# Selection products of older groups moved ahead of the newest group's sums, and the first weight splits moved ahead of group 1's

### What does this kernel compute?

```python
msgs = feat[src]
neigh = jax.ops.segment_sum(msgs, dst, num_segments=feat.shape[0])
rst = (1.0 + eps[0]) * feat + neigh
h = jnp.maximum(rst @ W1 + b1, 0.0)
h = h @ W2 + b2
return h + feat
# and around it: x = _layernorm(x + layer(x, ...))
```

### Which lines change?

`level2` is split in two. `choose_old` makes the products of all groups but the newest, and the steps call it ahead of the `quads` of the newest group; `choose_new` makes the last two products where `level2` stood. In `step_1` the `quads` of the loop move from ahead of `hidden_T(T, 1)` to behind it; in the first `step_1` they move to behind the first 16 products of layer 1. The splitting of the weights is reordered: pieces 2 to 6 ahead of group 1's sums (before: 2 and 3), and pieces 4 to 6 use the two banks `hp` in turn as scratch in place of the one bank `y`. In the last round's `step_2` the three parts of a group's `quads` are spread among layer 1's products. The number of products, gathers and copies is the same.

```diff
         def cut_room(q, h):
-            return hp[h][:, :] if q < TC else y[:, :]
+            return hp[h][:, :] if q < WPIECES - 1 else y[:, :]
 
         def halves_before(q, h):
-            if q < TC:
+            if q < WPIECES - 1:
                 return 2 * (q - 1) + h + 1 if q > 0 else 0
-            return 2 * q + h
+            return 2 * q + h if h > 0 else 0
 
...
                 h_hi(T, 0)
+                h_hi(T, 1)
                 sums_hi(4 * m + 2, 2, None if type(m) is int and m == 0 else 3 * m)
-                h_hi(T, 1)
                 rst_hi(T + 1)
...
             sums_hi(0, 0, None)
-            for q in range(2, 4):
+            for q in range(2, WPIECES - 1):
                 cut_weights(q)
...
             rst_hi(0)
-            for q in range(4, WPIECES):
-                cut_weights(q)
-
-            step_1(0, 0)
+            cut_weights(WPIECES - 1)
+
+            sums_hi(2, 2, None)
+            h_hi(0, 0)
+            h_hi(0, 1)
+            rst_hi(1)
             step_2(0, 1)
...
                 first = type(T) is int and T == 0
-                if not first:
+                if first:
+                    sums_lo(2, 2)
+                else:
                     residuals(T - 1, 2, m - 1)
...
                 add_bias(T, 1)
-                sums_lo(4 * m + 2, 2)
                 h_lo(T, 1)
...
                 one_hots(4 * m + 4, 0)
+                if not first:
+                    sums_lo(4 * m + 2, 2)
                 make_rst(T + 1, 1, m)
...
                 h_lo(T, 0)
-                sums_lo(4 * m + 3, 3)
-                add_bias(T, 1)
+                if type(m) is int and m == ROUNDS:
+                    add_bias(T, 1)
+                    sums_lo(4 * m + 3, 3)
+                else:
+                    sums_lo(4 * m + 3, 3)
+                    add_bias(T, 1)
                 h_lo(T, 1)
...
             sums_lo(0, 0)
-            for q in range(2, 4):
+            for q in range(2, WPIECES - 1):
                 cut_weights(q)
...
             rst_lo(0)
+            cut_weights(WPIECES - 1)
             double_x(0, 0)
-            for q in range(4, WPIECES):
-                cut_weights(q)
 
...
 
-            def quads(t, i, odd, lap):
+            def each_quad(t, i, odd, lap):
                 if not (type(t) is int and t == 0):
...
                     mm.then_inc(s_quad, 1)
-
-            def level2(T, f, groups):
-                pe.wait_ge(s_sel, T + 1)
-                if not (type(T) is int and T == 0):
-                    pe.wait_ge(s_rst, T)
-                pe.wait_ge(s_slo, groups[-1][0] + 1)
-                for g, (t, k) in enumerate(groups):
+                    yield
+
+            def quads(t, i, odd, lap):
+                take(each_quad(t, i, odd, lap), DEEP + 1)
+
+            def choose(T, f, groups, first, last):
+                for g in range(first, last):
                     i = ring_of[f, len(groups) - 1 - g]
...
                                        start=(g + s == 0), stop=(g == len(groups) - 1 and s == 1))
-                mm.then_inc(s_acc2, 1)
+                return mm
+
+            def choose_old(T, f, groups):
+                pe.wait_ge(s_sel, T + 1)
+                if not (type(T) is int and T == 0):
+                    pe.wait_ge(s_rst, T)
+                pe.wait_ge(s_slo, groups[-2][0] + 1)
+                choose(T, f, groups, 0, len(groups) - 1)
+
+            def choose_new(T, f, groups):
+                pe.wait_ge(s_slo, groups[-1][0] + 1)
+                choose(T, f, groups, len(groups) - 1, len(groups)).then_inc(s_acc2, 1)
 
...
                 if first:
-                    pe.wait_ge(s_wlo, 2 * TC)
+                    pe.wait_ge(s_wlo, 2 * (WPIECES - 1))
                 for h in range(HALVES):
...
                 hidden_T(T, 1)
+                choose_old(T + 1, 0, groups_of(m, 0))
                 take(two, 2)
...
                 take(two, 6)
-                level2(T + 1, 0, groups_of(m, 0))
-                take(two, 6)
+                choose_new(T + 1, 0, groups_of(m, 0))
+                take(two, 5)
                 rst_T(T + 1)
-                take(two, 6)
+                take(two, 7)
 
...
                 take(one, 16)
+                if type(T) is int and T == 0:
+                    quads(2, 2, 0, 1)
                 hidden_T(T, 0)
-                take(one, 8)
-                quads(4 * m + 2, 2, 0, 2 * m + 1)
-                hidden_T(T, 1)
-                take(two, 8)
-                level2(T + 1, 1, groups_of(m, 1))
-                take(two, 8)
-                rst_T(T + 1)
-                take(two, 8)
-
-            def step_2(m, T):
-                one, two = layer1(T), layer2(T)
-                take(one, 16)
-                hidden_T(T, 0)
-                quads(4 * m + 3, 3, 1, 2 * m + 1)
                 take(one, 8)
...
                 hidden_T(T, 1)
+                choose_old(T + 1, 1, groups_of(m, 1))
+                take(two, 2)
+                if not (type(T) is int and T == 0):
+                    quads(4 * m + 2, 2, 0, 2 * m + 1)
                 take(two, 6)
+                choose_new(T + 1, 1, groups_of(m, 1))
+                take(two, 5)
+                rst_T(T + 1)
+                take(two, 7)
+
+            def step_2(m, T):
+                one, two = layer1(T), layer2(T)
+                if type(m) is int and m == ROUNDS:
+                    group = each_quad(4 * m + 3, 3, 1, 2 * m + 1)
+                    take(one, 8)
+                    take(group, 1)
+                    take(one, 8)
+                    hidden_T(T, 0)
+                    take(group, 1)
+                    take(one, 8)
+                    take(group, 2)
+                else:
+                    take(one, 16)
+                    hidden_T(T, 0)
+                    quads(4 * m + 3, 3, 1, 2 * m + 1)
+                    take(one, 8)
+                take(two, 4)
+                hidden_T(T, 1)
+                take(two, 4)
+                choose_old(T + 1, 2, groups_of(m, 2))
+                take(two, 2)
                 if type(m) is int and m == ROUNDS:
...
                 take(two, 6)
-                level2(T + 1, 2, groups_of(m, 2))
+                choose_new(T + 1, 2, groups_of(m, 2))
                 take(two, 4)
...
             quads(1, 1, 1, 0)
-            level2(0, 0, groups_of(0, 0)[1:])
+            choose_old(0, 0, groups_of(0, 0)[1:])
+            choose_new(0, 0, groups_of(0, 0)[1:])
             rst_T(0)
...
             take(one, 8)
+            choose_old(T + 1, 0, groups_of(m + 1, 0))
             quads(PART + 1, 1, 1, PART // 2)
             hidden_T(T, 1)
-            take(two, 8)
-            level2(T + 1, 0, groups_of(m + 1, 0))
             take(two, 6)
+            choose_new(T + 1, 0, groups_of(m + 1, 0))
+            take(two, 5)
             rst_T(T + 1)
-            take(two, 10)
+            take(two, 13)
 
...
                 n = rows_of(T)
```

### Where does the old version spend its time?

One profiled execution on the slowest core, in us unless ns is written; L12 is line 12 of the kernel. 1 busy time (PEld: TensorE's weight loads), 2 busy tenths in 40 slices (PEclk: granted clock), 3 DMA queues, 4 the chain that ended last, 5 costly groups with the idle time before them and its releaser, 6 DMA issues.

```text
span 1021.0 us, 13790 instructions
## 1 busy us (share of the span) xinstructions
PE 924.9 (91%) x4807; PEld 592.0 (58%) x4807; DVE 441.6 (43%) x911; ACT 196.9 (19%) x343; POOL 741.0 (73%) x789
## 2 busy tenths in 40 slices
PE   3479999899898999989899898989989898998997
PEld 1156666566565655656565565656657564665756
DVE  5344544434343543434354343434444343444444
ACT  2332111112121211211121121211211121121121
POOL 6767777777777777777777777777777777777740
PEclk9589999989999998999999999989999999999999
DMA  8967778778777877777777777777877787787750
GB/s 309 318 190 239 244 232 249 233 230 241 232 239 229 242 239 231 239 231 241 230 240 241 229 241 228 243 231 230 252 229 237 230 245 230 229 252 230 230 170 19
DMA packets 80844, 236.68 MB, mean 232 GB/s; under 512 B 14792, under 2 KB 16590, under 8 KB 80824
## 3 DMA queue, kind: packets, MB, share of 16 engines
q0 software_dynamic: 62560, 205.05, 67.6%
q1 hardware_dynamic: 17844, 31.30, 8.4%
q10 hardware_dynamic: 420, 0.11, 0.1%
HBM read 223.59 MB, written 12.80 MB: 232 GB/s over the span
## 4 chain that ended last, share of the span: by engine, by line
POOL 57%; PE 19%; issue 19%; DMA 2%; ACT 1%; DVE 1%; ACTq 0%; POOLq 0%; DVEq 0%
POOL raw L368 57%; PE hp L1008 7%; PE y L1025 5%; PE acc L959 3%; PE acc L971 2%; DMA raw<-in_x_dram,idx_all 2%; PE turned L994 1%; PE turned L984 1%; DVE rstT_lo L637 0%; ACT rstT_hi L458 0%; ACT y L445 0%; ACT w_hi L438 0%; PE y L1120 0%; DVE w_lo L591 0%; PE hp L1120 0%
## 5 line engine op out<-in xcount | busy, mean ns | idle before, releaser
L368 POOL DMA_INDIRECT raw<-in_x_dram,idx_all x780 | 738.2, 946 | 242.0 <-issue 235.8
L959 PE MATMUL acc<-raw,onehot 128*32 128x512 f32 x1564 | 197.1, 629 | 56.1 <-DMA raw<-in_x_dram,idx_all 53.4
L1008 PE MATMUL hp<-w_hi,rstT_hi 128*128 128x512 f32 (+1 forms) x392 | 159.2, 406 | 13.1 <-DVE rstT_lo L637 11.8
L1025 PE MATMUL y<-w_lo,hT_hi 128*128 128x512 f32 x384 | 161.9, 422 | 0.0
L1008 PE MATMUL hp<-w_hi,rstT_lo 128*128 128x512 f32 (+1 forms) x392 | 160.9, 410 | 0.0
L1025 PE MATMUL y<-w_hi,hT_hi 128*128 128x512 f32 x384 | 160.9, 419 | 0.0
L1025 PE MATMUL y<-w_hi,hT_lo 128*128 128x512 f32 x384 | 157.3, 410 | 0.0
L1008 PE MATMUL hp<-w_lo,rstT_hi 128*128 128x512 f32 (+1 forms) x392 | 156.1, 398 | 0.0
L959 PEld LDWEIGHTS acc<-raw,onehot 128*32 128x32 f32 x1564 | 43.3, 112 | 164.8 <-issue 93.1
L620 DVE TENSOR_TENSOR sums_lo<-acc,sums_hi 128x512 fp32r<-128x512 f32 x66 | 45.7, 692 | 192.7 <-ACT sums_hi L451 192.7
L660 DVE SCALAR_TENSOR_TENSOR hT_lo<-turned,hT_hi 128x512 fp32r<-128x512 f32 (+1 forms) x98 | 67.4, 688 | 111.8 <-ACT hT_hi L465 111.8
(11 more groups left out here) (110 smaller groups left out, 677.1 us busy)
## 6 DMA issues: line engine op xcount, KB each, us to landing
raw<-in_x_dram,idx_all POOLq DMA_INDIRECT x780, 3.7
xt<-in_x_dram SPq DMA_DIRECT2D x48, 256.0 KB, 3.8
out_dram<-z SPq DMA_DIRECT2D x48, 256.0 KB, 3.6
stage<-in_L_gnn_W_dram SPq DMA_DIRECT2D x6, 512.0 KB, 11.1
hb<-in_L_gnn_W_dram SPq DMA_DIRECT2D x1, 512.0 KB, 4.7
z<-in_L_gnn_W_dram SPq DMA_DIRECT2D x1, 512.0 KB, 6.6
b1b<-in_L_gnn_b_dram SPq DMA_DIRECT2D x1, 512.0 KB, 10.3
stage<-in_dst_dram SPq DMA_DIRECT2D x1, 387.0 KB
```

What stands on the lines that cost most here:

```text
L368: pool.indirect_dma_start(out=raw[:, at, b, :], out_offset=None, in_=table[:, :], in_offset=bass.IndirectOffsetOnAxis(ap=idx_all[:, s:s + ...
L959: mm = pe.matmul(acc[b * QN:(b + 1) * QN, :], onehot[:, i, k, :], raw[:, at, b, :], start=(j == 0), stop=(j == max(n for n in range(DEEP) ...
L1008: mm = pe.matmul(hp[h][0:n, :], rstT[b][:, c, 0:n], w1[a][:, c, h * D:(h + 1) * D], start=(c == 0 and a + b == 0), stop=(c == TC - 1 and a ...
L1025: mm = pe.matmul(y[0:n, :], hT[a][:, j, 0:n], w2[b][:, j, :], start=(j == 0 and a + b == 0), stop=(j == HC - 1 and a == 1))
```

### How long did it take before?

| what | value |
|---|---|
| time, median of 3 runs | 1021.72 us (1021.12 to 1023.06) |
| the profiled execution's own time | 1023.08 us |
| its span | 1021.0 us |
| TensorE busy in products (PE) | 924.9 us, 91% |
| GpSimd busy (POOL) | 741.0 us, 73% |
| VectorE busy (DVE) | 441.6 us, 43% |
| ScalarE busy (ACT) | 196.9 us, 19% |
| chain that ended last | POOL 57%, PE 19%, issue 19%, DMA 2% |
| gathers (L368) | 780 issues, 946 ns busy each, 3.7 us to landing |
| GpSimd's idle time ahead of a gather, by releaser | issue 235.8 us in 774 pieces of at most 0.3; TensorE's sums (L959) 6.2 us in 6 pieces, the longest 2.6 |
| TensorE's waits for gathers (at L959) | 53.4 us in 19 waits, the longest 5.2 |
| TensorE's waits for `rstT_lo` (at L1008) | 11.8 us in 17 waits, the longest 1.5 |

### What did the forecast say?

The prediction took GpSimd's gathers, one every 1.25 us, to set the pace, with TensorE waiting for them. Its terms, -2.35 for the hold-up and -0.93 for the selection products, summed to -3.3 us: 1018.4 us, range 1016.2 to 1020.6.

### What happened to the run time?

The edit hardly moved the run time (-0.27%).

| | before | changed |
|---|---|---|
| time, median of 13 runs each, side by side | 1022.41 us | 1019.89 us |
| lowest to highest | 1021.12 to 1024.11 us | 1018.63 to 1021.83 us |
| ratio, 95% interval | | 0.9973 (0.9965 to 0.9982) |
| span of the profiled execution | 1021.0 us | 1017.8 us |
| GpSimd's longest idle time ahead of a gather, for TensorE | 2.6 us | 0.3 us |

The account below looks back on a forecast made before the run.

Parts of the forecast that it names:

- one gather is no longer held up ahead of the rounds: GpSimd ahead of the rounds: a gather idles 0.30 instead of 2.65 us, so all later gathers come 2.35 us earlier.
- group 2's sums, moved ahead of a transposition: TensorE ahead of the rounds: with these sums before the transposition that waits 6.39 us for VectorE, the hold-up goes.
- The four selection products: TensorE behind its last wait for a gather: four products of two older groups leave the remaining work, worth 0.93 us.
- moving quads inside the other steps: TensorE in the other steps: moving quads and selection products inside them keeps its work the same.
- The last round's hold-up of a gather: GpSimd in the last round: this second hold-up goes as well, but lies off the path, behind TensorE's last wait.
- The feared growth of the slow stretch: TensorE after its wait: some 20 more products at 0.63 instead of 0.39 us, 4.8 us more, giving 1023 us.
- the wait for a gather grows by 0.9 us: TensorE's wait of 3.48 us for a gather was said to grow by about 0.9 us, leaving its clock uncertain.
- its own terms of -2.35, -0.93 and 0: Earlier gathers -2.35 us, four selection products behind the last wait -0.93 us, moves inside the other steps no change.

Follow-up runs that it names:

- the new start alone: Kernel before plus weight pieces 2 to 6 ahead of group 1's sums, group 2's quads behind 16 layer 1 products: 0.9985, 1021.21 us; with filling products 1021.61 us.
- the old start: Weights and group 2's quads placed as before: kernel before with filling products, 1023.78 us; changed kernel with only its start put back, ratio 0.9987, 1020.78 us.

### Why the prediction came out as it did

The forecast was 1018.4 us and faster by 3.3; measured were 1019.89 us and faster by 2.8 (ratio 0.9973, interval 0.9965 to 0.9982).

- **The main cause: one gather is no longer held up ahead of the rounds.** GpSimd issues a gather every 1.25 us from start to end, so what one gather loses, all later ones lose. Before, one idled 2.65 us instead of 0.30 at 66.89 us, since the sums that free its buffer came late; afterwards none does. The 121st gather then started 2.24 us earlier, the 761st 2.50, and TensorE's last wait for a gather ended 2.72 us earlier, at 922.35 us. With products filling TensorE's waits, the kernel with the new start alone took 1021.61 us and that with the old start 1023.78: 2.17 us (about 1.6 to 2.9, an estimate from the times of both), beside the 2.35 that the trace of the kernel before gave.
- **What took it away was broader than forecast.** The forecast named group 2's sums, moved ahead of a transposition. Moving three weight pieces into VectorE's idle time was enough: with that alone, group 2's sums started at 57.06 instead of 65.06 us and no gather was held up there. And with the old start, splitting `level2` (the older groups' selection products made first, the newest group's later) left only 0.72 of the 2.35 us, because it acts ahead of the rounds as well.
- **The four selection products that the split takes from behind TensorE's last wait** were put at 0.93 us. There, six selection products took 1.76 us before, and the two that are left take 0.46, 1.30 less. Six layer 2 products took 0.70 less and the eight quads (the products that add a group's gathered rows up) 0.86 more, as the slow products stood elsewhere; so the stretch from the end of the wait to the next tile's layer 1 fell by 1.14 us. Over all rounds it fell by 1.39, from 8.75 us on average (13 rounds) to 7.36 (14 rounds), and the shortest fell by 1.00, from 7.38 to 6.38. The forecast was low because products there often run at TensorE's lower level, at 0.43 us from start to start instead of 0.23: in the last round the granted clock was 0.53 from 926 to 929 us in the kernel before, 0.50 from 922.3 to 924.2 us in the changed one, and 1.00 ahead of either wait.
- **The step that failed: that moving quads inside the other steps keeps TensorE's work the same.** In two of the last round's steps it did (34.03 and 34.09 us together). The spread quads of the third step cost 0.58 us: it took 19.48 us instead of 18.90, and 18.87 with the quads in one piece again. Three parts of the quads take 0.99 + 1.00 + 1.00 us apart and 2.71 together, layer 1's 24 products 6.01 instead of 5.80, and four layer 2 products behind the last part 1.12 instead of 0.93; the rest of the step is 0.10 shorter. In the time this could not be seen (ratio 0.9974 without the spread, 0.9973 with it).
- **The last round's hold-up of a gather costs nothing**, as forecast: without the spread it was back with 2.38 us, at the same time.
- **The feared growth of the slow stretch did not come.** That the wait for a gather grows by 0.9 us was forecast without a row for it. TensorE's last wait was 2.96 us long, not 3.48 + 0.9; its waits for gathers rose only from 53.4 to 54.9 us in sum, and those above 1 us in the rounds were 3.22 us long on average before and 3.10 afterwards. A single execution can still end on a long one: without the spread the last wait was 4.02 us, and the stretch behind it 8.45 instead of 7.53. Behind the changed kernel's last wait a product of layer 2 took 0.63 us at first and 0.39 later. Filling the waits with products raised the mean granted clock from 0.96 to 0.983 and 0.986, and the stretch behind the filler took 7.21 and 7.23 us. The Trainium skill, "TensorE: Matmul & The Clock Gate", Part 1, says that "the default state is throttled, and activity releases the throttle". The trace agrees: from 120 to 910 us the granted clock was 0.97 in the kernel before and 1.00 with the filler.

In the two traces -2.72 us came up to the last wait's end, -1.14 in the stretch behind it, +0.58 from the spread and +0.08 in the rest, -3.2 in all. That the forecast of -3.3 fits this sum so well is partly luck: beside its own terms of -2.35, -0.93 and 0 it missed by -0.37 (of which 0.23 are one gather that landed sooner), -0.21, +0.58 and +0.08, which nearly cancel. The time over all runs fell by 2.8 us, interval 1.8 to 3.6.

What stays open: with the new start alone, or the moved weights alone, the time fell by 1.5 us only (ratio 0.9985 for each, interval 0.9976 to 0.9993). Each interval still holds 2.35 us, but the two runs together speak for less: 1.0 to 2.0 us, an estimate from the spread of all their times. In both traces the last stretch was among the longest, 9.82 and 9.77 us against 8.67 before, and that accounts for it in these executions. Whether it does in all their runs was not seen; over all rounds the stretch was as long as before (8.87 and 8.77 us on average against 8.75). No run has the split without some of the gain at the start, so what the split gives by itself is read from the traces and not shown in the time.

### What carries over to other kernels?

Where one engine issues at a fixed pace from start to end, look through its timeline for the few places where it was held up: a hold-up at the start delays everything that follows (here 2.35 us, of which the runs gave back 1.5 to 2.2), and one after the last wait for that engine cost nothing here. Ahead of such a place, fill an engine's idle time with work that others wait for later. Products that can be made ahead of the last wait shorten the stretch behind it (here four products, by 1.0 to 1.4 us), while cutting work into pieces between products of another shape cost about 0.3 us at each cut.

### What did the runs show of the hardware?

The same stretch of TensorE's work behind a wait of about 2 to 4 us took from 7.38 to 9.94 us in one execution, by how many of its products ran at the lower of the clock's two levels: the granted clock was 1.00 throughout the shortest (804.7 to 812 us) and 0.50 at the start of the longest (684.7 to 688 us). The length of the wait alone does not order them. Three waits of the kernel before, from TensorE's timeline:

```profile
444.50 1.59 PE L959 MATMUL acc<-raw,onehot 128*32 128x512 f32 x8 [2.08 <-DMA raw<-in_x_dram,idx_all]
...
684.68 1.94 PE L959 MATMUL acc<-raw,onehot 128*32 128x512 f32 x8 [3.33 <-DMA raw<-in_x_dram,idx_all]
...
804.71 1.06 PE L959 MATMUL acc<-raw,onehot 128*32 128x512 f32 x8 [3.13 <-DMA raw<-in_x_dram,idx_all]
```

The wait of 2.08 us was followed by a stretch of 8.76 us, that of 3.33 by 9.94, that of 3.13 by 7.38; the eight quads right behind show it, with 1.59, 1.94 and 1.06 us. As only the last of these stretches counts, it can move the end by over 2 us, an estimate from these rows; that would be most of the spread from 1021.1 to 1024.1 us between runs of one kernel, but no run shows that it is.

Quads (stationary operand of 32 columns) in three places among wide products (128 columns) instead of in one made the last round's third step 0.58 us longer, 0.29 us for each place more; with one place again it took 18.87 us instead of 19.48.
